# One full-height mask matmul in place of four, a cap of three routing transfers, and a new order of the steps, in an attention and expert kernel on eight cores

## The diff under test

The mask matmul that opens a "max" bank, and the mask and maxima matmuls that open a "score" bank, each become one matmul over all 128 rows, where there were four on 32-row quarters. Each transfer of the routing rows from the fourth on first waits for the one three before it; each has a semaphore of its own. The lists of all engines are put in a new order: in PE's, the six "score" steps now have up projections and "gmax" steps between them, and the last up projection comes behind five of the six scores. In VECTOR's, "times.6" comes behind "gtop". In SYNC's, the load of the residual (xres) moves from the last load to ahead of the writing of q. The functions "weigh" and "wrows" follow the new semaphores. SCALAR's list is reordered as well and not shown.

```diff
 PE = steps("""
- xT.0@0 vbias@1 xT.1@2 xT.2@3 q@4 k.2@5 k.0@6 gate@7 vn.0@0 up.5.gate@3 up.3.gate@4 up.2.gate@6
-v.1@7 up.0.gate@5 up.6.gate@0 k.1@1 v.3@4 up.8.gate@5 vn.1@2 up.3.up@7 v.0@3 v.2@4 up.5.up@2 up.2.up@1 vn.2@0
-cwT@6 max.1.0@3 max.1.1@7 max.2.0@4 max.2.1@6 max.0.1@2 v.4@0 up.4.gate@3 up.0.up@5 gmax.own.0.2@6,1
-gmax.x.0.0@7,0 up.8.up@2 up.7.gate@4 up.1.gate@1 up.4.up@2 up.6.up@7 up.1.up@4 up.7.up@6 gmax.own.1.0@3,1
-gmax.full.0.2@0,2 gmax.full.0.0@7,5 max.0.0@4 score.0.1@3 score.2.1@1 score.1.0@4 down.0@3 gmax.own.0.0@0,7
-gmax.full.1.2@6,4 score.2.0@2 score.0.0@5 score.1.1@0 gmax.own.1.2@6,2 gmax.full.1.0@7,1 gmax.x.0.2@4,5 pv.0@0
-pv.1@1 pv.2@7 down.2 down.5 qfull.0@2 qfull.1@6 down.8 gscore.1.0@0,5 gscore.0.2@4,1 gscore.0.0@7,2 down.3
-down.6 gscore.1.2@6,5 gscore.2.0@7,2 gscore.2.2@4,0 gpv.0@1 gpv.1 down.1 down.4 gscore.4.0@5,6 gscore.3.2@2,1
-gscore.3.0@7,0 gpv.2@4 down.7 gscore.4.2@5,6 gpv.3 gpv.4 fold.0@2 fold.1@1 proj.0@7 proj.1@0
+
+xT.0@1 vbias@3 k.0@5 q@6 xT.1@7 xT.2@0 gate@2
+k.2@4 vn.0@1 up.8.gate@6 up.8.up@2 up.3.gate@5 k.1@3 v.1@4 up.4.gate@0 up.2.gate@7 v.0@1 up.2.up@5 up.0.up@6
+up.1.gate@4 up.0.gate@3 up.7.gate@7 v.3@5 up.6.gate@3 vn.1@4 max.2.1@2 vn.2@7 max.0.1@1 cwT@3 max.1.0@5
+up.1.up@6 max.0.0@2 up.3.up@0 max.2.0@1 max.1.1@3 gmax.own.0.2@5,4 gmax.full.1.0@7,2 gmax.full.1.2@0,6
+up.4.up@1 up.5.gate@5 up.7.up@2 score.1.0@6 score.0.0@1 gmax.own.1.0@5,4 gmax.full.0.2@2,0 gmax.full.0.0@6,3
+score.2.1@1 v.4@7 gmax.own.1.2@3,5 gmax.x.0.0@1,6 score.2.0@7 up.5.up@2 v.2@1 up.6.up@3 score.0.1@7
+gmax.own.0.0@5,2 gmax.x.0.2@1,4 score.1.1@0 pv.0@7 pv.1@6 pv.2@4 qfull.1@1 qfull.0@0 down.7@2 down.5
+gscore.1.0@5,7 gscore.0.2@3,6 gscore.0.0@0,4 down.1 gscore.1.2@1,5 down.2 gscore.4.2@7,3 gscore.3.0@0,6
+gscore.3.2@5,4 gpv.1@1 gpv.0 down.6 down.0 gscore.4.0@5,4 gscore.2.2@0,6 gscore.2.0@7,1 gpv.3@3 down.3 down.4
+down.8 gpv.4 gpv.2 fold.0@1 fold.1@4 proj.0@7 proj.1@0
 """)
 ...
 VECTOR = steps("""
-set.idle stats.0 stats.1 ln.0 ln.1 xl.0 xl.2 q k.0 xl.1 k.2 vnl.0 route.0 vbias route.1 v.1 route.2 v.3
-route.3 k.1 route.4 v.0 route.5 times.3 v.2 qx times.5 vnl.2 max.1.0 max.2.1 times.2 max.1.1 v.4 max.0.1
-max.2.0 gmax.own.0.3 times.8 gmax.x.0.0 gmax.own.0.2 gmax.x.0.1 times.4 times.6 times.0 times.1 gmax.own.1.0
-gmax.own.1.1 max.0.0 gmax.full.0.2 gmax.full.0.0 times.7 gmax.full.0.3 gmax.full.0.1 gmax.own.0.0
-gmax.full.1.2 gmax.own.0.1 gmax.full.1.3 gmax.full.1.1 gmax.full.1.0 gmax.own.1.3 gmax.own.1.2 gmax.x.0.3
-gmax.x.0.2 gtop lctx.0 lctx.1 z z2 ctx.0 ctx.1 out.0 out.1
+set.idle stats.0 stats.1 ln.0 xl.0 ln.1 q xl.2 k.0 vbias k.2 xl.1 route.0 vnl.0 route.1 route.2 route.3 v.1
+k.1 times.2 route.4 route.5 times.8 v.0 qx v.3 times.0 max.2.1 max.0.1 max.1.0 vnl.2 max.0.0 times.3 times.1
+max.2.0 gmax.own.0.2 gmax.full.1.1 gmax.full.1.3 times.4 gmax.own.0.3 times.7 gmax.full.1.2 max.1.1
+gmax.full.1.0 gmax.full.0.1 gmax.own.1.0 gmax.full.0.0 v.4 gmax.full.0.2 gmax.x.0.0 gmax.own.1.2 gmax.own.1.3
+times.5 v.2 gmax.own.1.1 gmax.full.0.3 gmax.x.0.1 gmax.x.0.3 gmax.x.0.2 gmax.own.0.1 gmax.own.0.0 gtop times.6
+lctx.1 lctx.0 z ctx.0 z2 ctx.1 out.0 out.1
 """)
 ...
 POOL = steps("""
-set.half set.low set.local_ends set.vg pow.0 pow.1 wqklo wlo.6 wlo.2 wlo.3 wlo.5 set.wglobal set.gtop wlo.4
-wlo.8 wlo.0 wlo.7 wlo.1 maxd.2.0 maxd.0.1 maxd.2.1 weigh.2 maxd.1.1 maxd.1.0 weigh.4 weigh.3 maxd.0.0 weigh.5
-weigh.7 weigh.1 weigh.6 weigh.8
+set.half set.low set.vg set.wglobal pow.0 pow.1 wqklo set.local_ends wlo.2 wlo.3 wlo.8 wlo.0 wlo.6 wlo.4 wlo.7
+wlo.1 wlo.5 set.gtop maxd.2.1 maxd.1.0 maxd.0.0 maxd.0.1 maxd.2.0 weigh.2 weigh.1 maxd.1.1 weigh.4 weigh.3
+weigh.5 weigh.7 weigh.6 weigh.8
 """)
 ...
 SYNC = steps("""
-x.0 x.1 halo up.1 wqkv wout up.0 up.2 planes q k.0 k.2 qstrips kstrips k.1 down cwT ostrips wrows xres out.0
+x.0 x.1 halo up.1 wqkv wout up.0 up.2 planes xres q k.2 k.0 qstrips kstrips k.1 down cwT ostrips wrows out.0
 out.1
 """)
 ...
@@ -353,7 +355,7 @@
         xres_loaded, planes_set = sem("xres_loaded"), sem("planes_set")
         q_written, k_written, o_written = sem("q_written"), sem("k_written"), sem("o_written")
         q_loaded, k_loaded, o_loaded = sem("q_strips_loaded"), sem("k_strips_loaded"), sem("o_strips_loaded")
-        cw_written, wrow_loaded = sem("cw_written"), [sem(f"wrow{i}_loaded") for i in range(NWP)]
+        cw_written, wrow_loaded = sem("cw_written"), [[sem(f"wrow{i}_{e}_loaded") for e in range(2)] for i in range(NWP)]
         is_set = {name: sem(f"{name}_set") for name in SET}
         wqk_hi_ready, wqk_lo_ready, repeat_ready = sem("wqk_hi_ready"), sem("wqk_lo_ready"), sem("repeat_ready")
         masks_ready, ones_ready, identb_ready = sem("masks_ready"), sem("vbd_ones_ready"), sem("identb_ready")
@@ -487,8 +489,12 @@
                     for i in range(NWP):
                         t = slice(EP * i // NWP, EP * (i + 1) // NWP)
                         for e in range(2):
+                            third = 2 * i + e - 3
+                            if third >= 0:
+
+                                sp.wait_ge(wrow_loaded[third // 2][third % 2], 16)
                             sp.dma_start(wrow[I * e:I * (e + 1), t, :],
-                                         rows[e, t].unsqueeze(0).broadcast_to([I, EP // NWP, OWN])).then_inc(wrow_loaded[i], 16)
+                                         rows[e, t].unsqueeze(0).broadcast_to([I, EP // NWP, OWN])).then_inc(wrow_loaded[i][e], 16)
                 elif kind == "out":
                     u = s[1]
                     sp.wait_ge(res_ready, nth(VECTOR, s))
@@ -604,8 +610,7 @@
                     if lead:
                         pe.wait_ge(masks_ready, nth(SCALAR, ("mask", "win_max")))
                     ps = fill(s)
-                    for r in head_rows:
-                        over(ps[r, :], identb[r, r], max_win[r, p, :], start=True)
+                    over(ps[:], identb[:], max_win[:, p, :], start=True)
                     if lead:
                         pe.wait_ge(q_loaded, 16)
                     if lead:
@@ -628,11 +633,9 @@
                     if lead:
                         pe.wait_ge(q_loaded, 16)
                     ps = fill(s)
-                    for r in head_rows:
-                        over(ps[r, :], identb[r, r], score_win[r, p, :], start=True)
-                    for r in head_rows:
-                        blocks = maxd[r, g, PBLK * p:PBLK * (p + 1), :].unsqueeze(2).broadcast_to([HROWS, PBLK, 2, BLK])
-                        over(ps[r, :].rearrange("p (j a q) -> p j a q", a=2, q=BLK), const16("neghead")[r, r], blocks)
+                    over(ps[:], identb[:], score_win[:, p, :], start=True)
+                    blocks = maxd[:, g, PBLK * p:PBLK * (p + 1), :].unsqueeze(2).broadcast_to([P, PBLK, 2, BLK])
+                    over(ps[:].rearrange("p (j a q) -> p j a q", a=2, q=BLK), const16("neghead"), blocks)
                     for b, col, q, cols in local_spans(p):
                         k0 = BLK * b
                         for r in head_rows:
@@ -1209,7 +1212,8 @@
                                        const16("eye32").unsqueeze(1).broadcast_to([P, PBLK, BLK]), ALU.mult).then_inc(maxd_ready, 1)
                 elif kind == "weigh":
                     n = s[1]
-                    pool.wait_ge(wrow_loaded[NWP * TILES[n] // EP], 2 * 16)
+                    for e in range(2):
+                        pool.wait_ge(wrow_loaded[NWP * TILES[n] // EP][e], 16)
                     taken(pool, ("up", n, "up"))
                     pool.tensor_tensor(hid[:, n, :], hid[:, n, :], wrow[:, TILES[n], :], ALU.mult).then_inc(hid_ready, 1)
```

More of the change, by code:

```diff
@@ L132 @@
+gscore.1.0@5,7 gscore.0.2@3,6 gscore.0.0@0,4 down.1 gscore.1.2@1,5 down.2 gscore.4.2@7,3 gscore.3.0@0,6
+gscore.3.2@5,4 gpv.1@1 gpv.0 down.6 down.0 gscore.4.0@5,4 gscore.2.2@0,6 gscore.2.0@7,1 gpv.3@3 down.3 down.4
+down.8 gpv.4 gpv.2 fold.0@1 fold.1@4 proj.0@7 proj.1@0
 """)
 SCALAR = steps("""
-ident small whi.4 repeat whi.6 whi.5 k16 wqkhi xh.0 whi.3 whi.2 xh.2 xT.0 k32 q k.0 xT.2 whi.0 whi.8 gate k.2
-xh.1 vnh.0 mask.late silu.3 silu.0 xT.1 silu.5 k.1 mask.win_max vg whi.7 silu.6 silu.2 identb whi.1 vnh.2 cwT
@@ L137 @@
[L137 to L140, removed]
+ident small k32 repeat k16 whi.4 wqkhi xh.0 whi.6 whi.2 xT.0 whi.3 whi.8 q xh.2 k.0 whi.0 gate whi.1 k.2 xh.1
@@ new lines @@
+xT.2 whi.5 vnh.0 xT.1 silu.3 silu.8 identb whi.7 k.1 wglobal silu.2 mask.win_max silu.0 silu.1 silu.7 silu.6
+ones vnh.2 silu.4 cwT mask.late vg mask.win_score silu.5 score.1.0 score.0.0 score.2.1 score.2.0 score.0.1
+score.1.1 norm.0 norm.1 qfull.0 norm.2 qfull.1 gscore.1.0 gscore.1.1 gscore.0.2 gscore.0.0 gscore.0.3
+gscore.1.3 gscore.0.1 gscore.1.2 gscore.3.2 gscore.3.3 gscore.3.0 gscore.3.1 gscore.4.2 sums.0 gscore.4.3
+gscore.2.1 gscore.4.1 gscore.2.0 gscore.2.2 gscore.4.0 gscore.2.3 tz sums.1
```

## The program it belongs to

```python
def reference(x, ...):
    xn = _layernorm(x, axis=-1)
    s = attn(xn, w_qkv, b_qkv, w_out, b_out)      # heads 0-3 causal, 4-15 window of 32
    g = _silu(ffn(xn, gate_w, gate_bias, Wg, Wu, Wd, Ws_g, Ws_u, Ws_d))
    return x + s * g
...
def ffn(x, ...):
    # 16 experts in 4 groups: best 2 groups, best 4 experts, weights normed to 2.5
    act = silu(x @ Wg.T) * (x @ Wu.T)
    y = einsum("nei,ne,ehi->nh", act, cw, Wd)
    return x + y + shared_expert(x)
```

## The kernel as it stood

| what | before |
|---|---|
| time, median of 3 runs | 90.32 us (89.75 to 92.3) |
| the profiled execution: time, span of its slowest core | 89.94 us, 88.2 us |
| spans of the eight cores in it | 82.7 to 88.2 us |
| PE busy, matmuls | 66.7 us (76%), 1027 |
| VectorE / ScalarE / GpSimd busy | 51.3 / 43.8 / 26.7 us |
| chain that ended last: PE, issue, VectorE, DMA | 70%, 9%, 8%, 5% |

### One profiled run, no edit

The page is one execution under the profiler, slowest core; times in us unless marked ns, Lnnn a source line. Parts: engine busy times, 40 slices in busy tenths (PEclk is TensorE's granted clock), DMA queues, the critical chain, the costliest instruction groups (busy, mean ns, idle before and its releaser), DMA issues.

```text
span 88.2 us, 2582 instructions; the slowest of 8 cores (82.7 to 88.2 us)
## 1 busy us (share of the span) xinstructions
PE 66.7 (76%) x1027; PEld 46.5 (53%) x1027; DVE 51.3 (58%) x135; ACT 43.8 (50%) x97; POOL 26.7 (30%) x42
## 2 busy tenths in 40 slices
PE   0000644999999999489999506999999999999940
PEld 0000512889878985376785304366965455447840
DVE  1258599134667589859899950075953950033760
ACT  2300930448764993990390200236598786986000
POOL 7342799205000033000889989500000000000000
PEclk9999999999999999999999997599999999999999
DMA  1988960206539727248979910000000000000002
GB/s 13 242 202 228 327 230 0 49 19 215 146 34 244 223 49 201 97 121 151 191 151 270 227 33 7 0 4 7 7 0 0 0 0 7 0 0 7 0 26 97
DMA packets 6396, 8.44 MB, mean 96 GB/s; under 512 B 1280, under 2 KB 4160, under 8 KB 6384
## 3 DMA queue, kind: packets, MB, share of 16 engines
q1 hardware_dynamic: 5808, 7.77, 35.7%
q10 hardware_dynamic: 576, 0.50, 2.1%
HBM read 7.04 MB, written 1.54 MB: 97 GB/s over the span
## 4 chain that ended last, share of the span: by engine, by line
PE 70%; issue 9%; DVE 8%; DMA 5%; POOL 2%; SPq 1%; POOLq 1%; DVEq 0%
PE bank L518 29%; PE bank L818 11%; PE bank L511 8%; PE bank L515 7%; PE bank L512 7%; DMA xin<-in_x 5%; DVE xin L963 5%; PE bank L581 3%; DVE sT L966 2%; PE bank L562 2%; POOL y L1186 1%; DVE st L1037 1%; SPq L430 1%; PE bank L591 1%; PE bank L592 1%
## 5 line engine op out<-in xcount | busy, mean ns | idle before, releaser
L931 ACT ACTIVATE prob<-bank 128x512 f32<-128x512 f32 (+1 forms) x26 | 12.7, 579 | 13.4 <-PE bank L518 13.4
L546 PE MATMUL bank<-k,xin 128*128 128x128 f32 (+1 forms) x9 | 3.4, 448 | 12.1 <-DVE xin L963 12.1
L1201 POOL TENSOR_TENSOR up_lo<-up_w,up_hi 128x256 fp32r<-128x256 f32 x9 | 6.4, 728 | 15.0 <-ACT up_hi L884 15.0
L1214 POOL TENSOR_TENSOR hid<-hid,wrow 128x512 f32<-128x512 f32 x8 | 10.0, 1265 | 1.0 <-DMA wrow<-cw_rows 0.9
L818 PE MATMUL bank<-hid,down_w 128*128 128x512 f32 x18 | 10.2, 680 | 0.0
L546 PEld LDWEIGHTS bank<-k,xin 128*128 128x128 f32 (+1 forms) x9 | 1.6, 181 | 13.5 <-issue 9.5
L511 PE MATMUL bank<-xh,up_hi 128*128 128x512 f32 x18 | 8.2, 458 | 0.0
L515 PE MATMUL bank<-xl,up_hi 128*128 128x512 f32 x18 | 7.8, 435 | 0.0
L952 ACT ACTIVATE hid<-bank 128x512 f32<-128x512 f32 x9 | 5.0, 598 | 5.6 <-PE bank L515 5.5
L512 PE MATMUL bank<-xh,up_lo 128*128 128x512 f32 x18 | 7.8, 434 | 0.0
L1116 DVE TENSOR_REDUCE mx_own<-bank 128x3 f32<-128x384 f32 x8 | 4.2, 550 | 5.9 <-PE bank L518 5.9
(11 more groups left out here) (162 smaller groups left out, 150.9 us busy)
## 6 DMA issues: line engine op xcount, KB each, us to landing
wrow<-cw_rows SPq DMA_DIRECT2D x8, 256.0 KB, 6.2
up_w<-in_w_up SPq DMA_DIRECT2D x3, 384.0 KB, 7.5
k_strips<-k_planes SPq DMA_DIRECT2D x1, 576.0 KB, 6.9
down_w<-in_w_down SPq DMA_DIRECT2D x1, 576.0 KB, 4.2
xin<-in_x SPq DMA_DIRECT2D x2, 256.0 KB, 3.7
q_strips<-q_planes SPq DMA_DIRECT2D x1, 512.0 KB, 6.2
k<-in_c ACTq DMA_DIRECT2D x1, 304.0 KB, 4.8
q_planes<-qk SPq DMA_DIRECT2D x1, 256.0 KB, 2.6
```

The source lines that it names most:

```text
L546: ins = pe.transpose(to, xin[0:n, CHUNKS[c][0] // P + i, :], ident[0:n, 0:n])
L931: freed(s, act.activation(prob_of(s)[:, 0:cols], full(act, s)[:, 0:cols], ACT.Exp, scale=Q_SCALE))
L1201: pool.tensor_tensor(up_lo[:, t], up_w[:, t], up_hi[:, t].bitcast(F32), ALU.subtract).then_inc(lo_ready, 1)
L1214: pool.tensor_tensor(hid[:, n, :], hid[:, n, :], wrow[:, TILES[n], :], ALU.mult).then_inc(hid_ready, 1)
```

## Expected

The prediction took the matrix engine (PE) to bound the kernel from about 15 us on. Its sum was 90.3 - 3 (hole) - 0.5 (clock) + 0.3 (other cores) = 87.1 us, range 84.8 to 90.2 us.

## On the chip

Faster: a run takes 6.0% less time than it did.

The changed kernel took 87.5 us in the median of four runs (84.19 to 88.12), beside 90.4 us for four runs of the kernel before. In some runs, three of these four among them, a pair of cores or two had a lower clock (0.84 to 0.89) and the time was longer, so each ratio here compares only the fast runs of both kernels. For the changed kernel these took 84.19, 84.95 and 85.08 us, the last two in addition to the four, and the ratio is 0.940 (0.929 to 0.950), about 5.4 us. The kernel became faster.

The account below looks back on a forecast made before the run.

Parts of the forecast that it names:

- The hole in the scores is PE running out of fetched instructions behind a full DMA: In the middle of the local scores: the 3.96 us "issue" wait is PE lacking fetched instructions while routing transfers fill the DMA.
- The hole shrinks by 3 us: In the local scores: the "issue" wait should shrink from 3.96 us to about 1 us, minus 3 us.
- Perhaps 0.5 us from the clock: Right behind the hole, where the clock was 0.88 and then lower: keeping PE busy gives back perhaps 0.5 us.
- The other cores have smaller holes, minus 0.3 us: Other cores, up to 5 us shorter, have smaller such holes and then set the end: 0.3 us off the gain.
- The cap can make the last routing rows later, by perhaps 1 us, yet they are needed only late: Routing transfers: last rows perhaps 1 us later, but their products are needed only in the long PE-bound end.
- The merged masks save no PE time: Mask matmuls: four side-by-side quarters took 0.23 us, as long as one over all rows should; 54 of 1027 matmuls go.
- The rival: Scores: hole hangs on small-matmul count, moves to another step; reordered maxima waits add a microsecond; 91 us, no separate chance given.

## Review

### Why the prediction was right in its outcome, and where its sum was off

**The main cause.** PE stood idle at the borders of its instruction blocks, most of all where queued routing transfers held a block back, and the change took these holes away only by lists and cap together. Before, each core waited 3.0 to 5.6 us on "issue", in two or three holes of up to 4.0 us; after, 0 to 2.8 us. With the new lists alone the kernel took 90.3 us (ratio 1.010), with lists and cap 85.5 to 85.7 us (0.953), with all three parts 0.940. So the cap was worth about 5% in this order. With the old lists, merge and cap together gave 2.3%; the cap alone was not seen to gain in any of its six runs, though no ratio could be formed for it (lowest 90.1 us).

**How it works, as far as shown.** The holes stand behind the same number of matmuls and weight loads on every core: 416 and 907 in the kernel before, 905 to 912 for the large one with the new lists and no cap. Each ends 2.2 to 3.1 us behind the place of a packet in the DMA queue of instructions. The new lists put up projections and value steps between the dense steps of small matmuls, so that more time passes from one border to the next, and this took away the early hole, in the maxima (median 2.2 us before, 0.2 after). The cap has no part in that hole: with the cap alone it stayed, at 1.6 to 3.0 us. Other loads may have: on core 3 before, the DMA share was 0.32 and 0.01 in the four microseconds that hold most of it, but 0.73 in the two ahead. The same lists brought the late border, at 42 to 45 us, under the eight queued routing transfers. Without the cap PE then stood for 3.3 to 5.5 us (lists alone). Transfers under way hold the instructions back: with at most three of them the packet of the late border came 6.3 us behind the one before it, with six 8.5 us, with all eight 9.9 us (medians of the cores), and the hole was 0 to 1.2, 1.6 to 4.2 and 2.4 to 4.6 us, all three with the merged masks. The Trainium skill, page "Runtime: NRT & Kernel Launch", section "Instruction fetch mechanics", says that an engine's instructions come in 16 KiB blocks of 256 by its sequencer's own DMA queue while the current block runs. The trace agrees on the size: 8 packets, 0.13 MB in the instruction queue that carries PE's, for 1027 matmuls and as many weight loads, and 491 of these from one hole to the next on every core, near two blocks. The section also calls a block crossing mostly hidden; here it cost up to 5.52 us, and the measurement decides.

**Step by step.**
- "The hole in the scores is PE running out of fetched instructions behind a full DMA": right in kind, shown by the holes' fixed place in the instruction stream, by the packet ahead of each hole's end, and by taking the cap away, which brought 2.4 to 4.6 us back. It was thought to be one hole. Every core had an earlier one in the maxima, 1.6 to 3.6 us, which began before any routing transfer was issued, and that one weighed more in the median (2.2 against 0.9 us).
- "The hole shrinks by 3 us": the median of the issue waits of a core fell from 4.2 to 1.0 us, so the size was right, though two holes made it up.
- "Perhaps 0.5 us from the clock": too small. On the slowest core before, PE ran at 0.50 of its clock, 1.2 GHz, from 54 to 57 us, right behind its hole, where the row of 50 to 55 us shows no more than a mean of 0.88; half of these 3 us, 1.5 us, is an estimate of the loss. In the kernel without the cap the low clock behind the hole went with 1.9 us beyond the hole itself. Before, core 3 ran 35 to 45 us at 0.63 and 0.68; in the changed kernel six of the eight cores had 0.97 to 1.00 over their whole span.
- "The other cores have smaller holes, minus 0.3 us": wrong. They waited 3.0 to 5.3 us on "issue", the slowest 5.6; all were to gain.
- The new place of the q and k matmuls between the transposes was left out of the sum, and no gain from it is shown. On core 3 the wait for the normed tiles went from 12.1 to 9.8 us, but with all lists put back, merge and cap kept, its median was 9.3 us, and 9.2 us with the new lists alone on the same chip.
- "The cap can make the last routing rows later, by perhaps 1 us, yet they are needed only late": right that it cost PE nothing. On core 3 the last of the eight transfers was issued at 46.7 us, where it was 41.7 us, and GpSimd waited 4.5 us for the rows, where it had not waited; but no core's PE waited more than 0.3 us for what GpSimd makes of them.
- "The merged masks save no PE time": they cost some. A max step went from 0.48 to 0.68 us, a score step from 0.77 to 0.89 us, with six of each 1.9 us of PE time. The Trainium skill, page "TensorEngine Tiling (Array Packing)", section "Key Properties", says that a change between tiling modes drains the engine; a full-height mask ahead of quarter matmuls is such a change, and the gap behind it, 0.31 in place of 0.23 us, agrees. Against this stand 54 matmuls and 54 weight loads fewer to fetch. Without the cap the merge took the median issue wait of a core from 5.4 to 3.6 us and gave 2.2% (1.010 to 0.988). With the cap it took that wait from 1.9 to 1.0 us, and whether it gained anything there is open: 1.3% by the middle values (0.953 to 0.940), with overlapping intervals.
- The rival, that the hole moves to another step and the time is 91 us, did not come true for the whole change, but its outcome is that of the lists alone: a larger late hole, 90.3 us, though by the DMA and not without it.

The forecast, 87.1 us, lies beside the measured median of 87.5, yet partly by luck: the ratio of comparable runs is a gain of 6.0%, 5.4 us, where the sum had 3.2 us, 3.5%. The clock term was too small, the second hole was missing and the 0.3 us taken off for the other cores rested on smaller holes that they did not have; the cost of the merge, which the sum put at nothing, went against them.

Open: why PE goes on only 2.2 to 3.1 us behind the packet, even with an idle DMA; how far a full DMA and how far the depth of the queue delays it; what the cap alone does to the time; and which moves in the lists matter, since they were only tested together.

### What to carry to other kernels

When "issue" ends PE's idle time, count the matmuls and weight loads ahead of the hole on every core: the same count everywhere means that PE waits for its next block of instructions. Then look for the instruction queue's packets: if the one ahead of the hole's end comes long after the packet before it, under a full DMA, hold back bulk transfers that are not urgent, few at a time; if not, put long matmuls between the dense runs of tiny ones. The two remedies may only work together, since moving the work also moves the point at which the next block is needed; test the parts alone before crediting one. One matmul in place of four concurrent quarters saves instructions, not PE time, and costs some at each change of shape.

### What was not expected of the hardware

- A packet of PE's instructions, 0.02 MB, took 1.1 and 1.35 us itself, but PE went on only 2.3 and 2.8 us behind the place of the packet, in the first case with the DMA idle.
- In core 3 before, the early hole was 3.27 us long, though the DMA share had fallen to 0.32 and then 0.01.
- A hole of 3.3 to 5.5 us was followed by some 5 to 9 us at 0.50 of the clock (1.2 GHz), although PE was busy again at once; this was read on seven cores of the two kernels with the new lists and no cap.
